# Two-layer transformer on eight cores: layer 1's first maxima turned in halves, its base matmuls placed in the last pair, layer 0's maxima split by GpSimd

## The diff under test

In layer 1, pair 0's eight short rows (queries of the first half) come first, then one long row, a turn of the first half's maxima, the other seven long rows, and a second turn. Six score tiles of the first half are placed behind the items 13, 15 and 16. The last query part's rotary work, its high and low copy and its loads move behind the tiles 21, 25 and 27. The base matmuls move from the entry to the tiles 66 to 80; they now open the accumulation in the banks of the output projection, so that VectorE's two additions of the base into `own` are gone. ScalarE sorts the first two query slots in place of GpSimd. In layer 0, GpSimd splits the maxima of the blocks 5 to 15, makes the high copy of the output weights, and does its normalisations at given tiles.

```diff
+NORM0_AT = {330: (0, 0), 336: (0, 1), 342: (0, 2), 348: (0, 3), 422: (1, 0), 430: (1, 1)}
+PLANT_AT = 356
+WO_LOW_AT = {PER_BLOCK + 8 * k + 5: k for k in range(KC)}
+HALVE_AT = {POS[ROWS_BY[b]]: b for b in range(AHEAD_TURNS, NB)}
...
 def items1():
-    seq = []
-    for p in range(PAIRS):
+    seq = [("row", 0, e, t) for t in range(TPC) for e in range(2)]
+    large = [("row", 0, e, t) for t in range(TPC, TT) for e in range(2)]
+    seq += large[:1] + [("turn", 0, 0, None)] + large[1:]
+    for p in range(1, PAIRS):
         rows = [("row", p, e, t) for t in range(TPC) for e, t in ((0, t + TPC), (1, t), (1, t + TPC), (0, t))]
-        ahead = 2
-        seq += rows[:ahead] + ([("turn", p - 1, None, None)] if p else []) + rows[ahead:]
+        ahead = 0 if p == 1 else 3
+        seq += rows[:ahead] + [("turn", p - 1, 1 if p == 1 else None, None)] + rows[ahead:]
...
-ROWS_BEHIND = (0, 1, 3, 4, 6, 8, 9, 10, 11, 12, 14, 16, 18, 20, 21, 22, 23, 24, 26, 28, 30)
+ROWS_BEHIND = (3, 4, 5, 6, 7, 8, 9, 10, 11, 13, 14, 16, 17, 19, 20, 21, 23, 24, 26, 27, 29, 30)
+EARLY_STEPS = 3
+SCORES_BEHIND = {13: 0, 15: 2, 16: 4}
...
-OUT1_AT = {73: 0, 79: 1}
-GATE_STEPS, GATES_FROM = 10, 59
-H_BEHIND = {2: 0, 4: 1}
-BASE_BEHIND = {1: 3, 5: 4, 8: 5, 11: 6, 14: 7}
-V1_BEHIND = {17: 0, 19: 1, 21: 2}
-V1_AT = {3: 3}
+OUT1_AT = {75: 0, 83: 1}
+BASE_AT = {66: 0, 68: 4, 70: 1, 72: 5, 74: 2, 76: 6, 78: 3, 80: 7}
+GATE_STEPS, GATES_FROM = 10, 66
+H_BEHIND = {1: 0, 5: 1}
+V1_BEHIND = {8: 0, 10: 1, 11: 2, 17: 3}
+LAST_ROPE_AT, LAST_HIGH_AT, LAST_LOW_AT = 21, 25, 27
...
+FIRST_BANKS = (4, 5, 6, 3, 2, 4, 5, 6)
...
-        PJ = ([("k", 0), ("q", 0), ("k", 1)] + [("q", m) for m in range(1, KC)] + ...
+        PJ = ([("k", 0), ("q", 0), ("q", 1), ("k", 1)] + [("q", m) for m in range(2, KC)] + ...
...
+            def halve0(b):                      # GpSimd
+                pool.wait_ge(halved, TURN_STEPS * b + 1)
+                pool.tensor_copy(hi, top).then_inc(halved, 1)
+                pool.wait_ge(halved, TURN_STEPS * b + 2)
+                pool.tensor_tensor(lo, top, hi.bitcast(F32), ALU.subtract).then_inc(halved, 1)
...
-            for i in range(BASE_EARLY):
-                base(i)
...
-                    mm = pe.matmul(bank(5 + o), oT1[:, k, o * P:(o + 1) * P], w_o1[k], start=k == 0, stop=k == KC - 1)
+                    mm = pe.matmul(bank(5 + o), oT1[:, k, o * P:(o + 1) * P], w_o1[k], start=False, stop=k == KC - 1)
...
-            pe.wait_ge(item1_done, SPARE_FREE)
-            for at in range(len(TILES1)):
+                if j in SCORES_BEHIND:
+                    scores1(SCORES_BEHIND[j])
+            for at in range(2 * EARLY_STEPS, len(TILES1)):
                 if at % 2 == 0:
                     scores1(at)
...
+                if at in BASE_AT:
+                    base(BASE_AT[at])
```

More of the change, by code:

```diff
@@ L165 @@
 PART_FROM, PART_STEP = 494, 5
-BASE_EARLY = 3
 PJ_EARLY = 1
@@ L214, with rows_of_turn @@
 P_RING1 = 6
-TURN1_AT = {item[1]: j for j, item in enumerate(ITEMS1) if item[0] == "turn"}
-ROWS1_BY = {p: max(j for j, item in enumerate(ITEMS1) if item[:2] == ("row", p)) + 1 for p in range(PAIRS)}
-ROWS_BEHIND = (0, 1, 3, 4, 6, 8, 9, 10, 11, 12, 14, 16, 18, 20, 21, 22, 23, 24, 26, 28, 30)
-TURNS_BEHIND = {1: 9, 2: 21, 3: 32}
-SPLIT_BEFORE = {end: p for p, end in ROWS1_BY.items()}
-TURNED1 = sum(item[0] == "turn" for item in ITEMS1[:AHEAD1])
-def tiles1():
-    return [(p, kt, c, e) for p in range(PAIRS) for kt in range(TT) for c in range(kt // TPC, NCH) for e in range(2)]
+TURNS1 = [item[1:3] for item in ITEMS1 if item[0] == "turn"]
+TURN1_AT = {item[1:3]: j for j, item in enumerate(ITEMS1) if item[0] == "turn"}
+def rows_of_turn(key):
+    p, c = key
+    return [j for j, item in enumerate(ITEMS1) if item[:2] == ("row", p) and (c is None or item[3] // TPC == c)]
+SPLIT_BEFORE = {max(rows_of_turn(key)) + 1: key for key in TURNS1}
+FIRST_ROW1 = {(p, e): min(j for j, item in enumerate(ITEMS1) if item[:3] == ("row", p, e)) for p in range(PAIRS) for e in range(2)}
+ROWS_BEHIND = (3, 4, 5, 6, 7, 8, 9, 10, 11, 13, 14, 16, 17, 19, 20, 21, 23, 24, 26, 27, 29, 30)
+TURNS_BEHIND = {1: 10, 2: 21, 3: 32}
+EARLY_STEPS = 3
+SCORES_BEHIND = {13: 0, 15: 2, 16: 4}
+def tiles1():
+    seq = []
+    for p in range(PAIRS):
+        steps = [(kt, c) for kt in range(TT) for c in range(kt // TPC, NCH)]
+        if p == 0:
+            early = [(kt, 0) for kt in range(EARLY_STEPS)]
+            steps = early + [step for step in steps if step not in early]
+        seq += [(p, kt, c, e) for kt, c in steps for e in range(2)]
+    return seq
 TILES1 = tiles1()
@@ L250, in large_before, with item_banks1 @@
     return sum(not small1(i) for i in range(j))
+FIRST_BANKS = (4, 5, 6, 3, 2, 4, 5, 6)
 SPARE_LARGE = 8
-def item_at1(j):
+def item_banks1(j):
+    if j < len(FIRST_BANKS):
+        return (FIRST_BANKS[j],)
     if small1(j):
-        return 4
-    return 2 if large_before(j) < SPARE_LARGE and large_before(j) % 2 else 5
+        return (4,)
+    return (2, 3) if large_before(j) < SPARE_LARGE and large_before(j) % 2 == 0 else (5, 6)
 def before1(j):
-    return max((i + 1 for i in range(j) if item_at1(i) == item_at1(j)), default=0)
-SPARE_FREE = max(j for j in range(len(ITEMS1)) if item_at1(j) == 2) + 1
+    return max((i + 1 for i in range(j) if set(item_banks1(i)) & set(item_banks1(j))), default=0)
+SPARE_FREE = max(j for j in range(len(FIRST_BANKS), len(ITEMS1)) if item_banks1(j) == (2, 3)) + 1
+LARGE_FREE = max(j for j in range(len(ITEMS1)) if item_banks1(j) == (5, 6)) + 1
 def later_items1():
@@ L515, in scores_bank1, with split_half @@
         def scores_bank1(t):
-            return bank((t + 2) % S_RING1)
+            return bank(t % (2 if t < 2 * EARLY_STEPS else S_RING1))
         def slot_prob1(p, kt, e):
             return prob1[(2 * (p * TT + kt) + e) % P_RING1]
+        def split_half(c):
+            n = MROWS * NX1
+            return split[0].rearrange("p t s u -> p (t s u)")[:, n * c:n * (c + 1)]
         def tile_cols1(kt, c):
@@ L792, in max_rows1 @@
             def max_rows1(p):
-                sp.wait_ge(item1_done, TURN1_AT[p] + 1)
-                for e in range(2 if p else 1):
+                sp.wait_ge(item1_done, TURN1_AT[(p, None)] + 1)
+                for e in range(2):
                     r = HALF * e + ROWS
@@ L818, in _, with load_pair1 @@
                 load_q1(n)
[L819 to L828, removed]
+            def load_pair1(p):
+                for n in range(2 * p, 2 * p + 2):
                     load_k1(n, slice(0, N), slot_in1[n])
                     load_q1(n)
-            for p in range(1, TURNED1):
-                max_rows1(p)
+            k1_at = ROPE.index(KC + 1)
+            store_parts1(ROPE.index(1))
+            sp.wait_ge(lo1_done, k1_at + 1)
+            for n in range(2):
+                pass_k1(sp, n)
+            store_parts1(k1_at)
+            max_half1(sp, 0, 0)
+            sp.wait_ge(stored1[KC + 1], 16 * KEPT1)
+            load_pair1(1)
+            max_half1(sp, 1, 0)
+            store_parts1(ROPE.index(2))
+            load_pair1(2)
             for at in range(len(TILES1)):
@@ L918, in norm @@
                 low(x_lo[:, k, cols], o, x_hi[:, k, cols], xo_ready)
[L920 to L926, removed]
+            def halve0(b):
+                top = maxes[b % 2].rearrange("p (t u) -> p t u", t=2)
+                hi, lo = split[b % 2][:, :, 0, :], split[b % 2][:, :, 1, :]
+                pool.wait_ge(halved, TURN_STEPS * b + 1)
+                pool.tensor_copy(hi, top).then_inc(halved, 1)
+                pool.wait_ge(halved, TURN_STEPS * b + 2)
+                pool.tensor_tensor(lo, top, hi.bitcast(F32), ALU.subtract).then_inc(halved, 1)
+            for tile in range(NB * PER_BLOCK):
+                if tile in WO_LOW_AT:
+                    k = WO_LOW_AT[tile]
+                    pool.wait_ge(wo_in, 16)
+                    pool.tensor_copy(wo_hi[:, k, :], wo[:, k, :]).then_inc(wo_hi_done, 1)
+                    pool.wait_ge(wo_hi_done, k + 1)
+                    low(wo_lo[:, k, :], wo[:, k, :], wo_hi[:, k, :], wo_ready)
+                if tile in HALVE_AT:
+                    halve0(HALVE_AT[tile])
+                if tile in NORM0_AT:
+                    pool.wait_ge(p_ready, tile)
+                    norm(*NORM0_AT[tile])
+                if tile == PLANT_AT:
+                    pool.wait_ge(pv_done, NG * TT)
+                    for n in range(NG // 2):
+                        pool.tensor_copy(k_slot1[n].bitcast(F32R), pad[:, 0:1].to_broadcast([P, N])).then_inc(ones1, 1)
+            norm(1, KC - 2)
             pool.wait_ge(item_done, len(ITEMS))
@@ L958, in _ @@
             pool.wait_ge(own_packed, 2 * KC)
[L959 to L965, removed]
+            for n in range(SORTED_BY_ACT, NG):
+                pool.wait_ge(q_sorted, n)
+                pool.wait_ge(slot_in1[n], 16 * 4)
+                sort_q1(pool.tensor_copy, n).then_inc(q_sorted, 1)
```

(74 more changed lines are left out.)

101 lines of the change are left out of this document (59 added, 42 removed).

## The program it belongs to

```python
x = x + attn0(xn) + ffn0(xn)       # xn = layernorm(x); x is 2 x 1024 x 512
#   attn0: 32 heads of 16, one K/V head for all, biases, softmax over 1024 keys
#   ffn0:  silu(gate) * up, 1376 wide
x = x + attn1(xn) + lora_moe(xn)   # xn = layernorm(x) again
#   attn1: rotary, 32 query heads, 8 K/V heads, causal softmax
scores = jnp.where(causal, xq @ xk.T / sqrt(16), -inf)
probs = softmax(scores);  out = (probs @ xv) @ Wo
#   lora_moe: base = xn @ W_base.T + b_base, top 2 of 8 experts of rank 16
```

## The kernel as it stood

| what | value |
|---|---|
| time, median of 3 runs | 725.96 us (724.14 to 729.23) |
| profiled execution, its time / span of its slowest core | 722.95 us / 720.9 us |
| spans of the cores | 710.9 to 720.9 us, granted clock 0.979 to 0.990 |
| PE busy | 687.5 us (95%) |
| DVE busy | 518.9 us (72%) |
| ACT busy | 409.1 us (57%) |
| POOL busy | 156.7 us (22%) |
| chain that ended last, by engine | PE 84%, DVE 10%, issue 3%, ACT 2% |

### One profiled run, no edit

How to read it: one execution, slowest core, us unless ns; L and a number is a source line. 1 busy time by engine, 2 the same in 40 slices (tenths; PEclk the granted TensorE clock), 3 DMA queues, 4 the chain that set the end, 5 groups by cost and what they waited for, 6 DMA issues and landing times.

```text
span 720.9 us, 11350 instructions; the slowest of 8 cores (710.9 to 720.9 us)
## 1 busy us (share of the span) xinstructions
PE 687.5 (95%) x4152; PEld 406.0 (56%) x4152; DVE 518.9 (72%) x964; ACT 409.1 (57%) x776; POOL 156.7 (22%) x137
## 2 busy tenths in 40 slices
PE   6999999999999999999999999999999989899897
PEld 5778777877777876334343333343345447465543
DVE  7423588788878877989998989999853077867722
ACT  2563322322312125999999999999884533136633
POOL 4245424324334252110000000530301021220000
PEclk9999999999999999999999999999999999969979
DMA  8557664444554641600000001200100053520000
GB/s 223 142 171 153 138 142 97 91 110 105 119 127 93 143 79 59 190 9 10 10 10 10 9 10 28 52 10 16 36 22 3 1 161 93 155 45 9 12 6 35
DMA packets 53691, 52.86 MB, mean 73 GB/s; under 512 B 10068, under 2 KB 37316, under 8 KB 53636
## 3 DMA queue, kind: packets, MB, share of 16 engines
q1 hardware_dynamic: 53378, 51.77, 29.2%
q10 hardware_dynamic: 258, 0.37, 0.2%
HBM read 41.63 MB, written 7.06 MB: 68 GB/s over the span
## 4 chain that ended last, share of the span: by engine, by line
PE 84%; DVE 10%; issue 3%; ACT 2%; DMA 1%; POOL 0%; SPq 0%; ACTq 0%; DVEq 0%; POOLq 0%
PE ps L1815 17%; PE ps L1735 14%; PE ps L1537 10%; PE ps L1538 9%; PE ps L1539 9%; PE ps L1648 5%; PE ps L1654 5%; DVE buffer L1290 3%; PE ps L1877 3%; PE ps L1922 2%; PE ps L1900 2%; PE ps L1770 2%; DVE buffer L1344 1%; PE ps L1976 1%; PE ps L1800 1%
## 5 line engine op out<-in xcount | busy, mean ns | idle before, releaser
L1290 DVE TENSOR_REDUCE buffer<-ps 128x1 f32<-128x512 f32 x512 | 330.7, 685 | 58.5 <-PE ps L1648 36.8
L1112 ACT ACTIVATE buffer<-ps 128x512 f32<-128x512 f32 x512 | 265.2, 605 | 33.4 <-PE ps L1735 29.0
L1735 PE MATMUL ps<-buffer 64*128 64x512 f32 x512 | 145.7, 434 | 1.1 <-ACT buffer L1112 1.1
L866 POOL TENSOR_TENSOR buffer<-buffer 128x512 fp32r<-128x512 f32 (+4 forms) x60 | 103.2, 1735 | 189.4 <-ACT buffer L989 140.5
L1735 PEld LDWEIGHTS ps<-buffer 64*128 64x128 f32 x512 | 71.3, 184 | 119.3 <-ACT buffer L1112 96.7
L1537 PE MATMUL ps<-buffer 128*128 128x512 f32 (+2 forms) x336 | 133.8, 398 | 4.2 <-DVE buffer L1230 2.1
L1815 PE MATMUL ps<-buffer 128*17 128x512 f32 x1024 | 134.8, 598 | 0.9 <-ACT buffer L1098 0.7
L1538 PE MATMUL ps<-buffer 128*128 128x512 f32 (+2 forms) x336 | 131.6, 392 | 0.0
L1539 PE MATMUL ps<-buffer 128*128 128x512 f32 (+2 forms) x336 | 131.5, 391 | 0.0
L1654 PE MATMUL ps<-buffer 64*128 64x512 f32 x332 | 122.8, 436 | 1.8 <-DVE buffer L1290 1.8
L1648 PE MATMUL ps<-buffer 128*128 128x512 f32 x180 | 71.8, 399 | 5.5 <-DVE buffer L1290 5.4
(11 more groups left out here) (150 smaller groups left out, 525.9 us busy)
## 6 DMA issues: line engine op xcount, KB each, us to landing
buffer<-in_wgu SPq DMA_DIRECT2D x40, 256.0 KB, 5.1
buffer<-qparts SPq DMA_DIRECT2D x72, 128.0 KB, 5.6
buffer<-in_wdn SPq DMA_DIRECT2D x20, 256.0 KB, 2.9
qparts<-buffer SPq DMA_DIRECT2D x16, 256.0 KB
buffer<-in_x SPq DMA_DIRECT2D x8, 256.0 KB, 5.4
buffer<-buffer SPq DMA_DIRECT2D x59, 32.0 KB, 2.7
buffer<-inverse SPq DMA_DIRECT2D x56, 32.0 KB, 1.8
buffer<-kparts SPq DMA_DIRECT2D x12, 128.0 KB, 3.4
```

What stands on the lines that cost most here:

```text
L866: pool.tensor_tensor(raw_lo, raw, hi.bitcast(F32), ALU.subtract).then_inc(done, 1)
L1112: act.activation(prob[at % P_RING], bank(score_bank(at)), ACT.Exp, scale=SCALE).then_inc(p_ready, 1)
L1290: dve.tensor_reduce((other if h[1] else maxes)[b % 2][:, u:u + 1], src, AX_X, ALU.max).then_inc(item_done, 1)
L1735: pe.matmul(bank(score_bank(at)), k_slot[r:r + HALF, kt * P:(kt + 1) * P].bitcast(F32R), q_slot[n][r:r + HALF, c, h % 2, :].bitcast(F32R), ...
```

## A guess before measuring

TensorE was taken to bound the kernel nearly everywhere, VectorE layer 1's entry after the change; 6 us earlier tiles, 3 us of tiles done and 2 us for a denser entry made 11 us, giving 715 us, range 705 to 725.

## Measured

The kernel now needs 2.5% more time.

The kernel became slower: 745.77 us median against 726.0 us in the same runs, a ratio of 1.0248 with a 95% interval of 1.0185 to 1.031.

A forecast was written before the change was run, and what follows sets the result against it.

The forecast's parts named there:

- The early start: Layer 1's entry: starting near 613 us, regular tiles begin near 632 us, 6 us earlier, six tiles done, estimated 3 us.
- the gain counted for the clock at the entry: Entry to layer 1's attention: 2 us more gained from a denser entry, whose waits and low clock now cost both.
- 19.1 us were summed up: Layer 1's entry, bound by VectorE: 21 reductions and their reads make 17.6 us, two turns about 1.5 us.
- The base: Last pair: the base's 4.5 us should fill TensorE's holes and hold the clock better; nothing counted either way.
- Layer 0's part: Layer 0: the maxima's split leaves VectorE for GpSimd; TensorE waits there only 2.2 us, so at most 1 us.
- The strongest way to the other side: Layer 1: TensorE waits for first-half maxima, clock falls, base paid in full at low clock: 731 us; slower by over 1% 0.08.

## Looking back

### Why the prediction was wrong

The forecast was 715 us and faster; the kernel took 745.8 us, 1.0248 times before.

The main cause of the slowdown is TensorE's granted clock in layer 1. Over the eight cores of a profiled execution 39.4 us of TensorE's time were withheld after the change and 12.3 us before (span minus span times clock), 27 us more, while span times clock fell by 6.3 us, 704.9 to 698.6. The mean span rose by 20.7 us, which is the difference of the two. The kernel with layer 0's part alone has the same 698.6 us of span times clock and 12.5 us withheld, and takes 718.7 us. By this bookkeeping the whole price of layer 1's part, 26.9 us in the mean span, is clock. As time at the low clock in which TensorE only waits counts too, the clock's true share is smaller: over the cores of seven variants the span grew by 0.63 to 0.76 us for each microsecond withheld, which gives an estimated 17 to 20 us for the clock and leaves 7 to 10 us for waits and order, among them one wait of 5.2 us. Two cores of one kernel, a variant with 30 matmuls added between the rows, show the clock's price without any difference in the program: one with a mean clock of 0.988 took 719.2 us, one with 0.963 took 734.0 us.

Point by point:

- The early start came as forecast on most cores, and was lost again at once. On core 5 the first scores stood at 611.1 us in place of 638.0, and the first regular tile at 622.9 us. Layer 0 had ended 9.8 us earlier on that core, so on the old clock this is 632.7 us, where the forecast had 632, with six tiles done. That it is so near is partly luck: by the same reckoning the rows began at 610.7 us where 613 was taken, and took 22.0 us up to that tile where 19.1 us were summed up. Counted in this way six other cores are near it, 3 to 7 us before their old start, but the slowest, core 1, came 3 us behind its old start. And by the end of pair 0 nothing was left of it: from the end of layer 0 core 5 needed 3.5 us more for it than before.
- The step that failed is the gain counted for the clock at the entry: "I count 2 us more for the denser entry, whose waits and low clock now cost both". The entry was no denser for TensorE: on core 5 it was busy for 16.7 and 16.3 us of the 20 us from 600 and from 620 us, against 20.0 and 17.2 us before. It waited up to 1.2 us at a time for VectorE at the long rows and the turns, the clock fell at about 615 us, and it then stood at 0.50 for some 44 us, and from 666 us for some 31 us more, where before it was low for some 14 and 10 us. Pair 1 took 30.6 us in place of 15.9, the wait of 5.2 us in it. With 68 matmuls of no use put before the rows the clock stayed at 1.00 until 640 us on that core and 16 us less were withheld, at the price of as much added work, so the thin stream there is shown to be what lets it fall. The Trainium skill, "TensorE: Matmul & The Clock Gate", section "A second HAM failure mode: psum-queue depth-cycling", describes TensorE idling briefly between groups of matmuls often enough that its clock goes to and fro. The trace agrees with the first half alone: no wait for VectorE in this stretch of core 5 was over 1.2 us, but the clock did not go to and fro, it stayed low for 44 us. In place of a gain of 2 us the clock cost an estimated 17 to 20 us.
- What the clock's fall and its long stay hang on is shown in part only. Early tiles among long rows are not all of it: on the slowest core the clock fell at about 607 us, 12 us before its first early score, behind waits of 0.38 and 0.76 us for the sorting that the change had moved to ScalarE, and no run put the sorting back. On core 5 the waits for VectorE from 600 us on summed up to 9.6 us against 8.3 us before, so their sum does not explain it either. Why the clock came back after some 14 us in the old order and after some 44 us in the new one stays open.
- Of the moves, the base's is cleared: with it back in the entry the kernel took 744.1 us and 39.0 us were withheld. With the last rotary part and the last pair's loads back as well it took 738.0 us and 26.7 us were withheld. The remaining 19 us above the kernel with layer 0's part alone (14 us in the mean spans of the profiled executions, all of it withheld time) belong to the rest of layer 1's part, the order of rows, turns and early tiles with the places that go with it (the gate's steps, the sorting on ScalarE); these were not taken apart. That the full-array value projections had to come late to raise the clock again was tried in both orders and is not so: moved early in the old order they left it at 719.8 us against 718.7.
- The wait for the last pair's slots was not foreseen at all. The late store queued behind nine issues of pair 0's output, and TensorE waited 5.2 us. With the order in the queue turned round the kernel took 739.7 us, 6 us less.
- The base was put at 4.5 us, "two of them 1.12 us": that row was one call of two instructions, and the eight calls take 8.4 us on the chain. They were to fill holes in the stretch from 680 to 700 us and "hold the clock better". They could not: on core 5 they ran from 698.0 to 715.1 us, at full clock, behind the low stretch, which belongs to the third pair and ended at about 697 us.
- Layer 0's part was put at 1 us at most. It gave 5.8 us (718.7 against 724.5 us, 0.9915 with an interval of 0.9886 to 0.9944), and the span of its value matmuls went from 294.7 to 289.2 us. The forecast read one line of TensorE's waits, 2.2 us, where a second line of the same view, with 1.8 us, waits for the same VectorE operation. From 200 to 580 us on core 5 the waits for VectorE fell from 4.2 us to 0.9 us with this part alone, which leaves some 2 us that they do not show. VectorE's splits and four of ScalarE's copies both left busy queues there; which of them paid was not separated. The attention of layer 0 also runs longer than the 527 us given for its end: its value matmuls stand from 283.6 to 578.3 us.
- The strongest way to the other side was named rightly in its outcome, the clock, but priced at 731 us, 5 us over the kernel of before where it came to 20, and with other steps: the clock fell at waits for VectorE's work on rows and turns, and the base was paid at full clock.

### What to carry to other kernels

Where VectorE or another engine sets the pace in a stretch, moving work of TensorE out of or ahead of that stretch is not free: price it with the clock of the whole stretch behind it, in both levels, before pricing waits. For each kernel compare span times granted clock and the withheld rest; if only the rest differs, undoing single moves by their own durations will mislead. Then check on the cores of one program how much of the withheld time is lost (here about 0.7 of it), and look at the slowest core too: its clock can fall elsewhere. And before a row is counted into a sum, see how many instructions one call makes, and what stands ahead of a late store in its DMA queue.

### What the runs showed of the hardware

- At the low clock TensorE could be busy for 18.90 of 20 us, by the profile, and stay there (0.51 from 640 to 660 us after the change), while with 18.37 us busy it had 0.94 in the same stretch before. The share of busy time does not tell which level is granted.
- In the profiled executions of six kernels with different orders of layer 1's work span times clock was 697.0 to 698.6 us; their mean spans ran from 711 to 738 us.
- Cores of one program that had the full clock up to 640 us and nearly the same to 660 us (0.76 and 0.71) parted afterwards, 0.50 against 0.86 in the stretch from 660 us, and ended 14.8 us apart. A kernel near this edge is a scatter over cores, and its time is that of the unluckiest.
- With one long wait of 5.2 us taken away the median fell by 6 us. Matmuls put before 27 rows and turns, where TensorE had ten waits of about a microsecond or less on core 5, lowered the withheld time by 16 us.
- A single wait did not lower the clock: in the kernel with 68 matmuls added TensorE waited 1.63 us for VectorE at 627 us on core 5, and the stretch from 620 to 640 us kept 1.00. Waits of 0.87 and 0.37 us at 649 and 651 us, where nothing was filled, stood just before it fell.
